# A new order of the side work within a head pair's period, gate work kept in PSUM, and three additions moved from POOL to DVE

### What is the reference?

```python
xn = layernorm(x)
q, k, v = heads(xn @ Wq), heads(xn @ Wk), heads(xn @ Wv)
q, k = rmsnorm(q, q_rms_w), rmsnorm(k, k_rms_w)
gate = softplus(einsum('bthd,hd->bht', k, u_n) / sqrt(D))
bias = where(causal, -dist * (softplus(omega) * slopes) * gate, -inf)
attn = softmax(einsum('bihd,bjhd->bhij', q, k) / sqrt(D) + bias)
y = einsum('bhij,bjhd->bihd', attn, v).reshape(B, T, H * D) @ Wproj
out = x + y + experts(xn)          # top 8 of 32, capacity 128, silu(gate) * up, down
```

### Which lines change?

The order of the side groups and their places among the 12 chunks are new. The projection of k is done one period earlier (three pairs ahead), the two values projections are apart (chunks 3 and 9, before 10 and 11), the gate is at chunk 8 (before 9), the bias rows at chunk 0 (before 1), the row sums of the second half at chunk 2 (before 1) and of the first half at chunk 10 (before 6). The gate's logits are no longer copied out of PSUM: ScalarE and DVE read them in the bank, DVE keeps its intermediate results in the same bank, and frees it when the bias is done. The last three additions of the second half (384, 256 and 128 queries for two heads) are made by DVE. The core of the diff:

```diff
+POOL_ADDS = range(HALF_DONE + 2, HALF_DONE + 6)
-PERIOD = [("k0", 2), ("k1", 2), ("aug0", 1), ("aug1", 1), ("sum1", -1), ("q0", 2), ("q1", 2), ("mx", 0),
-          ("pr0", -1), ("pr1", -1), ("nk0", 2), ("nk1", 2), ("sum0", 0), ("nq0", 2), ("nq1", 2), ("mgu", 0),
-          ("gate", 2), ("mrow", 1), ("meo", 0), ("v0", 1), ("v1", 1)]
+PERIOD = [("aug0", 1), ("aug1", 1), ("q0", 2), ("q1", 2), ("sum1", -1), ("mx", 0), ("v0", 1), ("pr0", -1), ("pr1", -1),
+          ("nk0", 2), ("nk1", 2), ("mgu", 0), ("nq0", 2), ("nq1", 2), ("gate", 2), ("v1", 1), ("mrow", 1), ("meo", 0),
+          ("sum0", 0), ("k0", 3), ("k1", 3)]
...
 # TensorE, chunk i of pair s
-                    if i == 0 and prep:
-                        project(s + 2, 1)
-                    if i == 1 and nxt:
+                    if i == 0 and nxt:
                         bias_rows(s + 1)
-                    if i == 1 and s > 0:
+                    if i == 1 and prep:
+                        project(s + 2, 0)
+                    if i == 2 and s > 0:
                         row_sums(s - 1, 1)
-                    if i == 2 and prep:
-                        project(s + 2, 0)
-                    if i == 3:
+                    if i == 2:
                         moe_step(s, i)
+                    if i == 3 and nxt:
+                        values(s + 1, 0)
...
                     if i == 6:
-                        row_sums(s, 0)
+                        moe_step(s, i)
                     if i == 7 and prep:
                         head_norm(s + 2, 0)
-                    if i == 8:
-                        moe_step(s, i)
-                    if i == 9 and prep:
+                    if i == 8 and prep:
                         gate(s + 2)
                     if len(maxima) == 4:
                         max_chunk(s + 1, maxima[3])
                     if i == 9 and nxt:
+                        values(s + 1, 1)
+                    if i == 10 and nxt:
                         max_row(s + 1)
                     if i == 10:
                         moe_step(s, i)
-                    if i >= 10 and nxt:
-                        values(s + 1, i - 10)
+                        row_sums(s, 0)
+                    if i == 11 and s + 3 < NPAIR:
+                        project(s + 3, 1)
...
 # ScalarE, chunk i of pair s
-                        inverse_sums(s, 0)
-                    if i == 7 and prep:
-                        inverse_rms(s + 2, 0)
+                        silu(s)
                     if i == 7 and prep:
                         round_off(s + 2, 1)
-                    if i == 8:
-                        silu(s)
-                    if i == 9 and prep:
+                        inverse_rms(s + 2, 0)
+                    if i == 8 and prep:
+                        softplus(s + 2)
                         round_off(s + 2, 0)
...
 # DVE
+                bank = use("gate", p)[0]
+                logit, g, g_slope, g_pos = (XB[:, bank, 2 * TB * k:2 * TB * (k + 1)] for k in range(4))
...
+                dve.wait_ge(S["bias_ready"], p + 1)
+                dve.sem_inc(spare_free[bank], 1)
...
-            def take_gate(p):
-                o, free = taken("gate", p)
-                v.tensor_copy(GT[:, 0, :], o[:, 0:2 * TB]).then_inc(S["gl_ready"], 1)
...
-                    if i in ADDED and i <= HALF_DONE:
+                    if i in ADDED and i not in POOL_ADDS:
                         add(s, i)
-                    if i == 9:
-                        expert_hidden(s)
                     if i == 9 and prep:
-                        take_gate(s + 2)
+                        gate_bias(s + 2)
+                    if i == 9 and nxt:
+                        take_values(s + 1, 1)
...
 # POOL
-                    if i in ADDED and i > HALF_DONE:
+                    if i in POOL_ADDS:
                         add(s, i)
...
-                    if i in (8, 10) and s + 2 < NPAIR:
-                        low(s + 2, 1 if i == 8 else 0)
-                    if i == 11 and s + 3 < NPAIR:
+                    if i == 4 and s + 3 < NPAIR:
                         split_weights(s + 3)
+                    if i in (7, 9) and s + 2 < NPAIR:
+                        low(s + 2, (9 - i) // 2)
```

More of the change, by code:

```diff
@@ L73 @@
 PREP = ["k0", "k1", "q0", "q1", "nk0", "nk1", "nq0", "nq1", "gate"]
-PERIOD = [("k0", 2), ("k1", 2), ("aug0", 1), ("aug1", 1), ("sum1", -1), ("q0", 2), ("q1", 2), ("mx", 0),
-          ("pr0", -1), ("pr1", -1), ("nk0", 2), ("nk1", 2), ("sum0", 0), ("nq0", 2), ("nq1", 2), ("mgu", 0),
-          ("gate", 2), ("mrow", 1), ("meo", 0), ("v0", 1), ("v1", 1)]
+PERIOD = [("aug0", 1), ("aug1", 1), ("q0", 2), ("q1", 2), ("sum1", -1), ("mx", 0), ("v0", 1), ("pr0", -1), ("pr1", -1),
+          ("nk0", 2), ("nk1", 2), ("mgu", 0), ("nq0", 2), ("nq1", 2), ("gate", 2), ("v1", 1), ("mrow", 1), ("meo", 0),
+          ("sum0", 0), ("k0", 3), ("k1", 3)]
 ORDER = [(_n, 0) for _n in PREP + ["aug0", "aug1"]] + [(_n, 1) for _n in PREP[:-1]]
-ORDER += [("mrow", 0), ("v0", 0), ("v1", 0), ("gate", 1)]
+ORDER += [("mrow", 0), ("v0", 0), ("v1", 0), ("gate", 1), ("k0", 2), ("k1", 2)]
 for _s in range(NPAIR):
@@ L150, in layer @@
         HI = HIT[:, :].rearrange("p (a t) -> p a t", a=2)
-        GT = sb("gate_work", [P, 6, 2 * TB])
+        GT = sb("gate_work", [P, 2, 2 * TB])
         QM, KM = ([sb(f"{n}{i}", [P, 2, T], r32) for i in range(2)] for n in ("QM", "KM"))
@@ L229, in layer @@
             "qk_ready", "hi_ready", "lo_k_ready", "lo_q_ready", "main_in0", "main_in1", "cross_hi_in", "cross_lo_in",
-            "v_ready", "u2_ready", "gl_ready", "gate_abs", "gate_exp", "gate_ln", "gs", "causal_ready",
+            "v_ready", "u2_ready", "gate_abs", "gate_exp", "gate_ln", "gs", "causal_ready",
             "bias_ready", "bias_rows_0", "bias_rows_1",
@@ L335, in _ @@
                     spread(s + 1)
+                load_w(s + 3)
                 load_experts(s)
-                load_w(s + 3)
                 load_wv(s + 2)
@@ L477, in moe_step @@
                 b = s % 2
-                if step == 3:
+                if step == 2:
                     pe.wait_ge(gather_in[b], 32 * (s // 2 + 1))
@@ L483, in moe_step @@
                     last.then_inc(S["spare_ready"], 1)
-                elif step == 8:
+                elif step == 6:
                     pe.wait_ge(S["xg_ready"], s + 1)
@@ L564, in _ @@
             gate(1)
+            project(2, 1)
             pe.wait_ge(S["ones_ready"], 1)
@@ L658, in take_projection @@
                 wait(act, S[("lo_q_ready", "lo_k_ready")[t]], p)
+                if t == 1 and p > 0:
+                    act.wait_ge(S["spare_ready"], use("gate", p - 1)[1])
                 for c in range(2):
@@ L686, in softplus @@
             def softplus(p):
-                act.wait_ge(S["gl_ready"], p + 1)
-                fn(GT[:, 1, :], GT[:, 0, :], ACT.Abs).then_inc(S["gate_abs"], 1)
+                o, _ = taken("gate", p)
+                fn(GT[:, 0, :], o[:, 0:2 * TB], ACT.Abs).then_inc(S["gate_abs"], 1)
                 act.wait_ge(S["gate_abs"], p + 1)
-                fn(GT[:, 2, :], GT[:, 1, :], ACT.Exp, scale=-1.0).then_inc(S["gate_exp"], 1)
+                fn(GT[:, 1, :], GT[:, 0, :], ACT.Exp, scale=-1.0).then_inc(S["gate_exp"], 1)
                 act.wait_ge(S["gate_exp"], p + 1)
-                fn(GT[:, 1, :], GT[:, 2, :], ACT.Ln, bias=1.0).then_inc(S["gate_ln"], 1)
+                fn(GT[:, 0, :], GT[:, 1, :], ACT.Ln, bias=1.0).then_inc(S["gate_ln"], 1)
             def take_bias(p):
@@ L807, in _ @@
             softplus(1)
+            split_values(1)
+            take_projection(2, 1)
+            square(2, 1)
             act.wait_ge(S["total_out"], 32)
@@ L816, in _ @@
                     exponentials(s, i)
-                    if i == 0 and prep:
-                        take_projection(s + 2, 1)
-                    if i == 1 and nxt:
+                    if i == 0 and nxt:
                         take_bias(s + 1)
                     if i == 1 and prep:
-                        square(s + 2, 1)
-                    if i == 1 and s > 0:
+                        take_projection(s + 2, 0)
+                    if i == 2 and s > 0:
                         inverse_sums(s - 1, 1)
-                    if i == 2 and prep:
-                        take_projection(s + 2, 0)
-                    if i == 3:
+                    if i == 2:
                         take_gathered(s)
@@ L830, in _ @@
                         square(s + 2, 0)
-                    if i == 4 and nxt:
-                        split_values(s + 1)
+                    if i == 3 and s + 3 < NPAIR:
+                        split_weights(s + 3)
                     if i == 5 and prep:
@@ L835, in _ @@
                     if i == 6:
-                        inverse_sums(s, 0)
-                    if i == 7 and prep:
-                        inverse_rms(s + 2, 0)
+                        silu(s)
                     if i == 7 and prep:
```

(72 more changed lines are left out.)

### What did one profiled run look like?

One profiled execution on the slowest core, in us unless ns is written; L12 is line 12 of the kernel. 1 busy time (PEld: TensorE's weight loads), 2 busy tenths in 40 slices (PEclk: granted clock), 3 DMA queues, 4 the chain that ended last, 5 costly groups with the idle time before them and its releaser, 6 DMA issues.

```text
span 846.3 us, 11786 instructions
## 1 busy us (share of the span) xinstructions
PE 769.6 (91%) x3778; PEld 469.8 (56%) x3778; DVE 498.3 (59%) x1265; ACT 454.8 (54%) x909; POOL 397.5 (47%) x266
## 2 busy tenths in 40 slices
PE   2647899999999999999999999999999999999994
PEld 2433656565565656565655657565565657564542
DVE  6666566566666265765666363566667572666422
ACT  2323365665656356666656463665656563654450
POOL 1020257373645446473736346373636556374552
PEclk9957599999999699999999796999999996999995
DMA  5181532607080623516080803408080714316104
GB/s 147 30 195 22 115 77 46 141 18 173 8 176 14 141 51 76 116 43 142 17 171 12 171 20 77 108 16 175 8 177 15 163 27 109 77 37 145 21 4 106
DMA packets 42041, 71.60 MB, mean 85 GB/s; under 512 B 6747, under 2 KB 27995, under 8 KB 41980
## 3 DMA queue, kind: packets, MB, share of 16 engines
q1 hardware_dynamic: 35324, 66.00, 34.5%
q0 software_dynamic: 6144, 4.72, 3.3%
q10 hardware_dynamic: 512, 0.13, 0.1%
HBM read 14.17 MB, written 5.65 MB: 23 GB/s over the span
## 4 chain that ended last, share of the span: by engine, by line
PE 84%; DVE 8%; ACT 3%; DMA 2%; issue 2%; POOL 0%; ACTq 0%; DVEq 0%; SPq 0%; POOLq 0%
PE AV L464 18%; PE SM L431 12%; PE ST L446 8%; PE ST L447 8%; PE XB L401 7%; PE XB L362 5%; PE XB L363 4%; PE XB L364 4%; PE XB L409 4%; PE XB L473 4%; PE XB L508 3%; ACT KM L700 2%; PE ST L452 2%; PE XB L491 2%; DVE causal_scores L944 1%
## 5 line engine op out<-in xcount | busy, mean ns | idle before, releaser
L1242 POOL TENSOR_TENSOR prob_sums<-prob_sums,probs 128x1024 f32<-128x1024 f32 (+3 forms) x112 | 212.7, 1899 | 156.1 <-ACT probs L754 110.0
L754 ACT ACTIVATE probs<-ST 128x512 f32<-128x512 f32 (+3 forms) x320 | 133.4, 463 | 95.3 <-PE ST L452 59.5
L431 PE MATMUL SM<-KM,QM 96*128 96x512 f32 (+3 forms) x384 | 168.5, 444 | 13.9 <-DVE row_max L944 5.9
L944 DVE CUSTOM_DVE_ANT_0 causal_scores<-SM,causal_of_max 128x128 bf16<-128x128 f32 (+3 forms) x256 | 123.7, 489 | 68.6 <-PE SM L431 64.9
L431 PEld LDWEIGHTS SM<-KM,QM 96*128 96x128 f32 x384 | 72.6, 190 | 126.3 <-issue 44.2
L446 PE MATMUL ST<-cross 128*128 128x512 f32 (+3 forms) x384 | 141.0, 375 | 0.8 <-ACT prob_sums L754 0.6
L464 PE MATMUL AV<-probs,v 128*64 128x512 f32 (+3 forms) x640 | 136.3, 506 | 0.0
L447 PE MATMUL ST<-QM,KM 97*128 97x512 f32 (+3 forms) x384 | 133.9, 356 | 0.0
L947 DVE TENSOR_REDUCE row_max_halves<-SM 128x1 f32<-128x512 f32 x128 | 88.3, 690 | 47.7 <-PE SM L431 47.4
L446 PEld LDWEIGHTS ST<-cross 128*128 128x128 f32 x384 | 75.6, 197 | 33.8 <-issue 22.5
L1228 POOL DMA_INDIRECT residual_and_experts<-expert_rows,slot_token_pair x32 | 53.2, 1663 | 80.5 <-DMA residual_and_experts<-expert_rows,slot_token_pair 78.0
(11 more groups left out here) (138 smaller groups left out, 1255.7 us busy)
## 6 DMA issues: line engine op xcount, KB each, us to landing
cross<-qk_hi SPq DMA_DIRECT2D x64, 256.0 KB
cross<-qk_lo SPq DMA_DIRECT2D x64, 256.0 KB, 6.5
KM<-qk_hi SPq DMA_DIRECT2D x32, 256.0 KB, 4.0
QM<-qk_hi SPq DMA_DIRECT2D x32, 256.0 KB, 4.8
w_gate_up<-in_gup SPq DMA_DIRECT2D x16, 192.0 KB
w_raw<-in_w SPq DMA_DIRECT2D x16, 128.0 KB, 6.2
w_down<-in_dwn SPq DMA_DIRECT2D x16, 96.0 KB
token_table<-attn_out_T SPq DMA_DIRECT2D x1, 1280.0 KB, 5.7
```

Source lines behind the costliest of these rows:

```text
L431: mm(SM[:, g % 2, 0:w], QM[b][0:MROW, a, ib * P:(ib + 1) * P], KM[b][0:MROW, a, j0:j0 + w], start=True, stop=True).then_inc(S["max_scores" ...
L754: fn(probs(s, i)[:, a, :], ST[:, a, 0:w], ACT.Exp).then_inc(S["probs_ready"], 1)
L944: v.tensor_tensor_reduce(biased[:, g % 2, 0:w], SM[:, g % 2, 0:w], causal[:, CH - w:CH], 1.0, NEG, ALU.add, ALU.max, o).then_inc(S["max_ta ...
L1242: g_.tensor_tensor(sums, sums, probs(s, i), ALU.add).then_inc(S["sums_added"], 1)
```

### What were the times without the change?

| what | before |
|---|---|
| time, median of 3 runs | 857.01 us (844.54 to 857.22) |
| the profiled execution's own time | 848.37 us |
| its span | 846.3 us |
| TensorE (PE) busy | 769.6 us, 91% |
| DVE busy | 498.3 us, 59% |
| ScalarE (ACT) busy | 454.8 us, 54% |
| POOL busy | 397.5 us, 47% |
| chain that ended last | PE 84%, DVE 8%, ACT 3%, DMA 2%, issue 2% |

### What happened to the run time?

New time over old: 1.0131, so slower.

The changed kernel takes 861.17 us in the median (860.13 to 861.33, 4 runs), the kernel before 852.45 us in the same set of runs: a ratio of 1.0131, 95% interval 1.0086 to 1.0176. It is slower by 1.3%. Executions of one kernel differ, with how long the clock stands at half: in thirteen later runs of the kernel before the mean granted clock was 0.914 to 0.934, and the ratios here leave out a run that is over 1.5% above the fastest of its kernel. The profiled execution took 860.13 us, with a span of 858.2 us. TensorE is busy 773.8 us of it (90%), DVE 510.6 (59%), ScalarE 452.5 (53%), POOL 341.7 (40%, from 47%).

What follows compares the result with a forecast made beforehand. TensorE was taken to bound the loop over the sixteen head pairs. From the profiled 848.4 us: 848.4 - 13.5 + 6 - 18 = 823, a little more for runs with more falls: 826 us, range 806 to 850.

Steps and rivals of the forecast that it cites:

- the additions moved to DVE: DVE's three more additions a period count zero, as it is busy only 28.66 of 45 us; POOL gets slack.
- the clock, counted at minus 18 us: Behind the gate's two-column matmuls: a values projection moved away and wider neighbours give fewer or shorter falls, minus 18 us.
- The wait of the row sums goes: Row-sum matmuls wait 0.96 us for the bias rows' bank in 14 periods; earlier bias rows remove it, minus 13.5 us.
- Tighter hand-overs: Other row sums behind the max row, q normalisation behind a rounding, v1 bank behind DVE's bias work: 0.4 us a period, plus 6.
- 27 us from one trace: Loss to half-clock stretches in the profiled run, each fall behind the gate costing about 6.8 us.
- The slower end that the prediction named: Hand-overs stall TensorE 1.5 us a period and the gate still drops the clock as often: about 868 us; slower 0.08.

Runs made afterwards that it cites:

- qlow_after_add: The changed kernel with one wait more: POOL starts the low part of q only after DVE's addition of chunk 9; 849.69 us, 0.9983 of the kernel before.

### Why was the prediction wrong?

The prediction was 826 us (806 to 850) and the kernel took 861.17 us, 1.3% more than the 852.45 us of the kernel before in the same runs. Two terms of its sum failed: the additions moved to DVE, counted at nothing, and the clock, counted at minus 18 us. The additions are the main cause of the slower time: the first of them stood ahead of the gate bias in DVE's list, and with the gate bias put first alone the kernel took 839.25 us, 0.9848 of the time before. For the traced execution the prediction's sum was 823 us, and the changed kernel's traced execution took 860.1, 37 us more: about 20 us are the clock's term (2 us more where 18 less were forecast), and nearly all the rest are waits that the additions and the new order brought.

- **The wait of the row sums goes: minus 13.5 us.** Right. The 0.96 us a period are gone from the trace; 0.2 us are left in the whole span.
- **Three more additions on DVE count zero, since DVE is busy only 28.66 of 45 us.** This step failed, and it is the main cause of the measured time. Busy time says nothing of the place: the addition of chunk 9 was put ahead of the gate bias and the values' copy, which TensorE needs one chunk later. And it runs against POOL's low part of q (what the rounding of q leaves), which held it to 2.40 us where it takes 0.96 alone. The max row then waits 1.07 us and the expert output 0.72 us in periods that have the full clock at that place. With only the gate bias and the copy moved ahead of the addition, the kernel took 0.9848 of the time before, not 1.0131: 2.8% of 852 us, 24 us. In the traces about 10 us of that are a shorter half clock (44.5 us instead of 63.7), which also differs between executions of one kernel. With the three additions given back to POOL it took 0.9886. With POOL kept off until the addition was done, it took 0.9983. A period without a fall of the clock took 47.3 us in the changed kernel, 45.7 with POOL kept off and 45.0 with the gate bias first, so the collision with POOL is about two thirds of the loss in such a period, and the addition's place ahead of the bias the rest.
- **Tighter hand-overs cost 0.4 us a period, 6 us in all.** About right where they can be seen apart from the additions. Periods without a fall grew by 1.5 to 2.3 us in the changed kernel, though the 0.96 us wait was gone from them. With the gate bias and the copy ahead of the additions they took 44.9 to 45.2 us, after 45.4 before: the order without that delay costs 0.4 to 0.8 us of the 0.96 us won, and gives a net 0.2 to 0.5 us a period. Of the hand-overs that the prediction named, the v1 bank behind DVE's bias work is the 0.72 us wait; the larger wait, of the max row for the gate's bank, it did not name.
- **Fewer or shorter falls of the clock: minus 18 us.** Wrong. In the traced executions the falls became shorter (3.4 to 10.2 us instead of 13.65) and more (nine instead of four in the first fifteen periods), and the half clock held 63.7 us instead of 59.5. The prediction saw rightly that the clock falls just after the gate: with the gate's sixteen matmuls widened from 2 to 128 columns and nothing else, the kernel before lost all four falls and went from 855.45 to 827.67 us in the same runs, 28 us. That the prediction had read 27 us from one trace is close partly by luck: there the two periods that share a fall took 49.79 and 46.98 us where one without takes 45.4, so a fall cost about 6.0 us and not 6.8, four of them 24, and that execution, of 848.37 us, was faster than the median. What failed is the step from the cause to the change: the new order moved the gate's neighbours and left the cause. The gate's thin matmuls stayed together, 1.84 us at a stretch, and seven of the nine falls still began 2.3 to 3.4 us after a gate's start. The other two began 9.0 us after one, as the two new waits ended, with TensorE busy 1.40 of 3.00 us.

The slower end that the prediction named, 868 us by hand-overs that stall TensorE 1.5 us a period and a clock that the gate still drops, is near to what was measured. The stall came for the most part from the additions, and not from the hand-overs by themselves.

The granted clock has two levels in the records of all eight traces, 1.00 and 0.50; what a window shows between them is a mean. The falls of the changed kernel with the gate's matmuls 256 columns wide (899.67 us) came behind two waits of 1.18 and 0.72 us, with TensorE busy 1.67 of 3.00 us; no run took these waits away alone, so that they drop the clock is not shown. The four falls of the kernel before are of another kind: they came after the profile showed TensorE busy 3.00 of 3.00 us with the gate's matmuls (2.00 of 2.00 us in the windows ahead of the other three), so no wait of TensorE stood just ahead of them.

With both faults mended, gate bias first and the gate 128 columns wide, the changed kernel took 816.41 us, 0.9555 of the time before. Against the kernel before with the wide gate alone (0.9683) that is 0.9555 / 0.9683 = 0.987: the new order, the gate work in PSUM and the additions on DVE behind the gate bias are together worth about 1.3%.

Open is why the falls of the changed kernel are shorter; that one values projection no longer stands behind the gate fits, but was not tried by itself. Open too is why only some gates drop the clock, and only two of the seven periods with both new waits. Two smaller new waits were not isolated either and stay in all variants of the new order: the row-maximum matmuls' 0.43 us a period for DVE, whose list has the scaling of y and a copy of values ahead of that maximum in chunk 3, and a score wait of up to 0.85 us in some periods of the changed kernel, where ScalarE stands before the rounding of the weights until their load lands (36.1 us in 12 waits over the span).

### What carries over to other kernels?

- Work given to an engine with idle time was not free here: DVE was busy 28.66 of 45 us, and the kernel took 861.17 us with the first of the added additions ahead of the gate bias and 839.25 with it behind. Look at what stands behind such work in the engine's list and who waits for that, and at what POOL does while DVE works on it. Put what the bottleneck engine waits for ahead of what only has to be done some time.
- A stretch of matmuls that the profile shows as busy can still be where TensorE's clock falls, as it was here with two columns (four falls of 13.65 us, PE busy 3.00 of 3.00 us) and not with 128 (none of the four). Look at the granted clock in windows of a few microseconds, find what ran just before each fall, and change that and not its neighbours.

### What did the runs show of the hardware that was not expected?

- An addition on DVE with both inputs in SBUF took 2.40 us instead of 0.96 because an instruction of POOL had begun 0.79 us ahead of it: with that instruction kept back until the addition was done (`qlow_after_add`) it took 0.96 us.
- A step of the gate on DVE with one of its two inputs in PSUM ran beside POOL in 0.18 us. Before, the gate's second step on DVE read both inputs from SBUF and took 0.65 us while POOL worked, and its first step took 1.55 us, where it took 0.18 us or less in the four periods in which POOL stood still. With one of the two inputs in PSUM the second step took that 0.18 us, in the changed kernel with POOL kept off until the addition was done: there POOL's low part of q ran from 188.13 to 190.49 us, over the whole step. In the changed kernel itself POOL stood still at that time, so its 0.17 us for the first step is no proof. The kernel before, then the one with POOL kept off (start us, us):

```profile
188.51 1.55 DVE L877 SCALAR_TENSOR_TENSOR gate_work<-gate_work 128x16 f32<-128x16 f32 x1 [0.15 <-DVE v L931]
190.09 0.65 DVE L880 TENSOR_TENSOR gate_work<-gate_work,minus_omega 128x16 f32<-128x16 f32 x1
...
188.17 0.18 DVE L888 TENSOR_TENSOR XB<-XB,minus_omega 128x16 f32<-128x16 f32 x1
```

- The gate's sixteen matmuls with 128 columns of f32 instead of 2 took hardly longer (34.5 us over all gates instead of 32.7 in the kernel before) and the falls behind them went; with 256 columns they took twice as long (3.65 us a gate instead of 1.84).
